# A mixture's down products with tokens on the partitions, its weights applied on the way out of PSUM, and its first units moved

### Which function is being tuned?

```python
x1 = res + o                       # o ends with the output projection, @ wo
h2 = rmsnorm(x1, ln2_w)
t = h2.reshape(-1, D)
logits = t.astype(jnp.float32) @ router_w
sig = jax.nn.sigmoid(logits)
_, topi = jax.lax.top_k(sig + router_bias, TOPK)
aff = jnp.take_along_axis(sig, topi, axis=-1)
aff = aff / jnp.sum(aff, axis=-1, keepdims=True)
combine = jnp.zeros((T, E), jnp.float32).at[jnp.arange(T)[:, None], topi].set(aff)
gate = jnp.einsum('td,edi->tei', t, wg)
up = jnp.einsum('td,edi->tei', t, wu)
act = jax.nn.silu(gate) * up
moe = jnp.einsum('te,tei,eid->td', combine.astype(t.dtype), act, wd)
return x1 + moe.reshape(B, S, D)
```

### What does the change do?

A unit's down product now takes the split act as the stationary side, 128 tokens at a time, and the 256 columns of `wd` as the moving one; every unit's product stands alone in PSUM, and VectorE adds it, times the token's weight, to the row in `x1` (`weighted_rows`). The weights' transposes, `sel0`, the matmul with it, the copies of the sum and `back` are gone. Gate and up have two banks each, and the loop over experts is unrolled. Units 0 and 1 are issued before and after the last output projection. `features1` makes only the transposed form; the rows come from transposing that (`rows1`). Slot indices are computed on VectorE alone, ahead of the table of block experts.

```diff
+        UNITS = [(0, 0), (1, 0), (0, 1), (1, 1)] + [(c, h) for c in range(2, E0) for h in range(2)]
+        NU = len(UNITS)
+
+        def gate_bank(p):
+            return [X2, X0][p % 2][:] if p else qbanks[:, 2, :]
+
+        def up_bank(p):
+            return [X3, X1][p % 2][:] if p else qbanks[:, 3, :]
+
+        def last_unit(c):
+            return max(p for p in range(NU) if UNITS[p][0] == c)
+
+        def feature_bank(t):
+            return qbanks[:, t % 4 if t < 6 else t - 6, 0:KD * P].rearrange("p (k n) -> p k n", k=KD)
+
+        def down_tile(t):
+            return qbanks[:, t // 2, (t % 2) * D:(t % 2 + 1) * D]
...
             def features1(t):
 
-                pe.wait_ge(s_x2, t + 1)
+                pe.wait_ge(s_ev, 4 * (NU - 2) + t + 1)
                 if t >= 2:
                     pe.wait_ge(s_fc, t - 1)
-                    pe.wait_ge(s_rows, t - 1)
-                b = qbanks[:, t % 2, :].rearrange("p (k n) -> p k n", n=P)
-                pe.matmul(qbanks[:, 2 + t % 2, 0:D], wbd1[:, t, :], x1[:, t, :], start=True, stop=True)
+                b = [X0, X1][t % 2][:, :].rearrange("p (k n) -> p k n", n=P)
                 for k in range(KD):
                     last = pe.matmul(b[:, k, :], x1[:, t, k * P:(k + 1) * P], wbd1[:, t, :], start=True, stop=True)
                 last.then_inc(s_fT[1], 1)
 
+            def rows1(t):
+
+                pe.wait_ge(s_fc, t + 1)
+                if t >= 2:
+                    pe.wait_ge(s_rows, t - 1)
+                for k in range(KD):
+                    last = pe.transpose([X2, X3][t % 2][:, k * P:(k + 1) * P], ft[:, t, k, :], ident[:])
+                last.then_inc(s_rT, 1)
+
             def logits1(t):
 
-                pe.wait_ge(s_fc, t + 1)
+                if t == 0:
+                    pe.wait_ge(s_ev, 4 * (NU - 1))
                 for k in range(KD):
-                    last = pe.matmul(X2[:, t * E1:(t + 1) * E1], ft[:, t, k, :], gw[:, k, :],
+                    last = pe.matmul(qbanks[:, 1, t * E1:(t + 1) * E1], ft[:, t, k, :], gw[:, k, :],
                                      start=k == 0, stop=k == KD - 1)
                 last.then_inc(s_lg[1], 1)
 
...
+            def half_product(dst, w_h, w_l, hf):
+                r = slice(hf * BANK, (hf + 1) * BANK)
                 for k in range(KD):
-                    last = pe.transpose(back_bank(t)[:, k * P:(k + 1) * P], outT[:, k, t * P:(t + 1) * P], ident[:])
-                last.then_inc(s_bk, 1)
+                    last = passes(dst, w_h[:, k, :], w_l[:, k, :], featT_h[:, k, r], featT_l[:, k, r],
+                                  k == 0, k == KD - 1)
+                return last
+
+            def gate(p):
+
+                c, hf = UNITS[p]
+                pe.wait_ge(s_wsl, c + 1)
+                pe.wait_ge(s_fTl, (hf + 1) * T // 2)
+                if p >= 3:
+                    pe.wait_ge(s_fst, p - 1)
+                half_product(gate_bank(p), wA_h[c % 2], wA_l[c % 2], hf).then_inc(s_G, 1)
+
+            def up(p):
+
+                c, hf = UNITS[p]
+                if p == 2:
+                    pe.wait_ge(s_x1, T)
+                if p >= 3:
+                    pe.wait_ge(s_act, p - 1)
+                half_product(up_bank(p), wB_h[c % 2], wB_l[c % 2], hf).then_inc(s_U, 1)
+
+            def down(p):
+
+                c, hf = UNITS[p]
+                pe.wait_ge(s_al, p + 1)
+                pe.wait_ge(s_wcl, c + 1)
+                before = [q for q in range(p) if UNITS[q][1] == hf]
+                if before:
+                    pe.wait_ge(s_ev, 4 * (before[-1] + 1))
+                elif hf:
+                    pe.wait_ge(s_sgc, 1)
+                else:
+                    pe.wait_ge(s_fTl, T)
+                for i in range(T // 2):
+                    r = slice(i * P, (i + 1) * P)
+                    last = passes(down_tile(hf * T // 2 + i), act_h[:, p % 4, r], act_l[:, p % 4, r],
+                                  wC_h[c % 2][:], wC_l[c % 2][:], True, True)
+                last.then_inc(s_D, 1)
...
+            pe.wait_ge(s_fTl, 4)
+            gate(0)
+            up(0)
             features0(4)
             features0(5)
-            pe.wait_ge(s_rwl, 1)
-            pe.wait_ge(s_ol, KV * T - 1)
-            logits(0)
             pe.wait_ge(s_ol, KV * T)
             output(0, 4, (T - 1) % 2)
             features0(T - 2)
             output(4, H, (T - 1) % 2)
-            mixture()
-            for t in range(3):
-                back(t)
+            pe.wait_ge(s_rwl, 1)
+            logits(0)
+            gate(1)
+            features0(T - 1)
+            up(1)
+            logits(1)
+            sigmoid_T(0)
+            gate(2)
+            sigmoid_T(1)
+            up(2)
+            gate(3)
+            up(3)
+            down(0)
+            gate(4)
+            up(4)
+            down(1)
+            down(2)
+            for p in range(5, NU):
+                gate(p)
+                up(p)
+                down(p - 2)
+            down(NU - 2)
+            down(NU - 1)
+
             pe.wait_ge(s_wbd[1], BT)
-            pe.wait_ge(s_mx0[1], 2)
             for t in range(T):
                 features1(t)
-                if t + 3 < T:
-                    back(t + 3)
                 if t >= 1:
+                    rows1(t - 1)
...
+            def split_c(c):
+
+                if c >= 2:
+                    act_e.wait_ge(s_D, last_unit(c - 2) + 1)
+                    act_e.wait_ge(s_wcl, c - 1)
+                nc.scalar.activation(wC_h[c % 2][:], wd_s[:, c, :], ACT.Copy).then_inc(s_wch, 1)
+
+            def silu(p):
+
+                act_e.wait_ge(s_G, p + 1)
+                if p >= 2:
+                    act_e.wait_ge(s_act, p - 1)
+                nc.scalar.activation(gate_s[:, p % 2, :], gate_bank(p), ACT.Silu).then_inc(s_fst, 1)
+
+            def high(p):
+
+                act_e.wait_ge(s_act, p + 1)
+                if p >= 4:
+                    act_e.wait_ge(s_D, p - 3)
+                nc.scalar.activation(act_h[:, p % 4, :], act[:, p % 2, :], ACT.Copy).then_inc(s_ah, 1)
 
             def run_mixture():
...
+
+                high(0)
+                sigmoid(0)
+                sigmoid(1)
+                split_c(0)
+                for p in range(2, NU):
+                    silu(p)
+                    high(p - 1)
+                    if p == 2:
+                        act_e.wait_ge(s_w0[1], 16 * 3)
+                    if p == 3:
+                        split_ab(2)
+                        split_c(1)
+                    if p >= 4 and p % 2 == 0 and p // 2 + 1 < E0:
+                        split_ab(p // 2 + 1)
+                    if p >= 5 and p % 2:
+                        split_c(p // 2)
+                high(NU - 1)
...
+            silu(0)
             features_high(4)
             features_high(5)
-            act_e.wait_ge(s_w0[0], 16 * 3)
-            split_ab(0, 0, False)
+            split_ab(1)
...
-            def first_product():
-
-                dve.wait_ge(s_fst, 1)
-                dve.wait_ge(s_U, 1)
-                V.tensor_tensor(prod[:], gate_s[:], bK[:], ALU.mult).then_inc(s_prd, 1)
+            def act_product(p):
+
+                dve.wait_ge(s_fst, p + 1)
+                dve.wait_ge(s_U, p + 1)
+                if p >= 2:
+                    dve.wait_ge(s_al, p - 1)
+                V.tensor_tensor(act[:, p % 2, :], gate_s[:, p % 2, :], up_bank(p), ALU.mult).then_inc(s_act, 1)
+
+            def weighted_rows(p):
+
+                c, hf = UNITS[p]
+                dve.wait_ge(s_D, p + 1)
+                before = [q for q in range(p) if UNITS[q][1] == hf]
+                if before:
+                    dve.wait_ge(s_ev, 4 * (before[-1] + 1))
+                else:
+                    dve.wait_ge(s_xs, (hf + 1) * T // 2)
+                for t in range(hf * T // 2, (hf + 1) * T // 2):
+                    V.scalar_tensor_tensor(x1[:, t, :], down_tile(t), comb[:, t * E0 + c:t * E0 + c + 1],
+                                           x1[:, t, :] if before else xin[:, t, :], ALU.mult, ALU.add).then_inc(s_ev, 1)
...
             def router0():
 
-                c = per_expert(comb, E0)
                 dve.wait_ge(s_sgT, 1)
-                V.tensor_copy(per_expert(sig, E0), per_expert(bV, E0))
-                choose(E0, TOPK0, rbias, bV)
-                first_product()
+                V.tensor_copy(sig[:, 0:T * E0], qbanks[:, 2, 0:T * E0]).then_inc(s_sgc, 1)
+                dve.wait_ge(s_sgc, 1)
+                choose(E0, TOPK0, rbias, sig)
+                act_product(2)
                 combine(E0, sig)
-                then(V.tensor_copy(comb3[:, :, 0:E0], c))
-                then(V.tensor_tensor(c, c, comb3[:, :, 0:E0], ALU.subtract))
-                then(V.tensor_copy(comb3[:, :, E0:2 * E0], c))
-                V.tensor_tensor(comb3[:, :, 2 * E0:3 * E0], c, comb3[:, :, E0:2 * E0], ALU.subtract).then_inc(s_cb3, 1)
-
-                dve.wait_ge(s_cz, 1)
```

(200 more changed lines are left out.)

72 lines of the change are left out of this document (18 added, 54 removed).

### What did one profiled run look like?

The page is one execution under the profiler, slowest core; times in us unless marked ns, Lnnn a source line. Parts: engine busy times, 40 slices in busy tenths (PEclk is TensorE's granted clock), DMA queues, the critical chain, the costliest instruction groups (busy, mean ns, idle before and its releaser), DMA issues.

```text
span 489.9 us, 7606 instructions
## 1 busy us (share of the span) xinstructions
PE 422.5 (86%) x2547; PEld 341.5 (70%) x2547; DVE 269.4 (55%) x632; ACT 193.3 (39%) x486; POOL 205.7 (42%) x221
## 2 busy tenths in 40 slices
PE   0688799999999999877899999987999999999800
PEld 0457589889898988764577777864677777777500
DVE  2668847475646657655533324498444444444447
ACT  3464625343434435353423332452344444444200
POOL 5684121221312121234355543034677777777400
PEclk9979899999999999998999999999899999999965
DMA  6870000000000008009994000200233333333276
GB/s 189 282 208 4 1 1 1 1 0 0 0 0 0 0 0 239 21 2 267 192 231 84 0 0 0 88 1 13 88 105 107 97 102 104 108 98 107 77 240 199
DMA packets 36841, 39.90 MB, mean 81 GB/s; under 512 B 5345, under 2 KB 31889, under 8 KB 36689
## 3 DMA queue, kind: packets, MB, share of 16 engines
q1 hardware_dynamic: 31649, 26.99, 20.0%
q0 software_dynamic: 5024, 12.59, 8.3%
q10 hardware_dynamic: 144, 0.00, 0.0%
HBM read 31.31 MB, written 8.26 MB: 81 GB/s over the span
## 4 chain that ended last, share of the span: by engine, by line
PE 73%; DVE 12%; DMA 5%; POOL 4%; issue 3%; ACT 2%; SPq 0%; POOLq 0%; DVEq 0%; ACTq 0%
PE qbanks L860 12%; PE bank L879 8%; PE bank L490 8%; PE bank L492 7%; PE bank L491 7%; PE bank L529 5%; PE qbanks L490 4%; PE qbanks L492 4%; PE qbanks L491 4%; DVE x L1832 3%; PE bank L520 3%; PE qbanks L850 2%; POOL crows L1267 2%; PE bank L869 2%; DMA wqkv<-in_L_ffn_wq 2%
## 5 line engine op out<-in xcount | busy, mean ns | idle before, releaser
L860 PE MATMUL qbanks<-w,xT 128*128 x188 | 64.9, 469 | 0.0
L1391 POOL DMA_INDIRECT expert_rows<-yb,sidx x47 | 46.4, 987 | 20.1 <-issue 10.7
L1383 POOL DMA_INDIRECT xg<-feature_rows,gidx x47 | 45.9, 976 | 15.8 <-issue 12.2
L879 PE MATMUL bank<-w_s,aT 88*128 x188 | 48.5, 379 | 1.4 <-DVE aT L1768 1.4
L1774 DVE TENSOR_TENSOR prod<-h,qbanks 128x176 f32<-128x176 f32 x47 | 15.9, 338 | 53.9 <-ACT h L1199 53.9
L879 PEld LDWEIGHTS bank<-w_s,aT 88*128 88x128 f32 x188 | 35.4, 189 | 14.1 <-issue 1.9
L1317 POOL TENSOR_TENSOR qk<-qk,rot 128x512 f32<-128x512 f32 x16 | 20.4, 1276 | 56.3 <-DVE rot L1480 56.3
L860 PEld LDWEIGHTS qbanks<-w,xT 128*128 128x128 f32 x188 | 32.6, 194 | 10.2 <-issue 0.5
L490 PE MATMUL bank<-wo_h,oT_h 128*128 128x256 f32 x128 | 37.9, 296 | 0.7 <-DVE oT_l L1608 0.7
L492 PE MATMUL bank<-wo_h,oT_l 128*128 128x256 f32 x128 | 35.8, 280 | 0.0
L491 PE MATMUL bank<-wo_l,oT_h 128*128 128x256 f32 x128 | 35.8, 279 | 0.0
(11 more groups left out here) (237 smaller groups left out, 1087.0 us busy)
## 6 DMA issues: line engine op xcount, KB each, us to landing
w<-in_L_ffn_w_routed SPq DMA_DIRECT2D x4, 1408.0 KB
back<-expert_rows SPq DMA_DIRECT2D x8, 512.0 KB, 7.4
w_s<-in_L_ffn_w_routed SPq DMA_DIRECT2D x2, 1408.0 KB
wqkv<-in_L_ffn_wq SPq DMA_DIRECT2D x4, 512.0 KB, 6.8
wo_raw<-in_L_ffn_wo SPq DMA_DIRECT2D x4, 512.0 KB, 4.6
wa<-in_L_ffn_qnorm_w SPq DMA_DIRECT2D x1, 1024.0 KB, 10.0
wg_s<-in_L_ffn_wg SPq DMA_DIRECT2D x2, 512.0 KB, 5.5
wu_s<-in_L_ffn_wu SPq DMA_DIRECT2D x2, 512.0 KB, 6.7
```

The costliest lines, as they stand in the source:

```text
L860: last = pe.matmul(qbanks[:, 2 + i % 2, 0:2 * HID], xT[i % 2][:, k, :], w13[:, k, bass.ds(e, 1), :].rearrange("p a n -> p (a n)"), start=k ...
L879: last = pe.matmul(down_bank[i % 2][:, 0:D], aT[i % 2][0:HC, k, :], w2_s[0:HC, k, bass.ds(e, 1), :].rearrange("p a n -> p (a n)"), start=k ...
L1383: nc.gpsimd.indirect_dma_start(xg[i % RING][:], None, feat[:, :], bass.IndirectOffsetOnAxis(ap=gidx[:, i:i + 1].bitcast(U32), axis=0),).th ...
L1391: nc.gpsimd.indirect_dma_start(yrows[:, :], bass.IndirectOffsetOnAxis(ap=sidx[:, i:i + 1].bitcast(U32), axis=0), yb[i % RING][:], None,).t ...
```

### How fast was the old version?

| what | us |
| --- | --- |
| median of three runs | 488.65 |
| the profiled execution: its time, its span in the trace | 491.74, 489.9 |
| busy in the span: TensorE, VectorE, ScalarE, GpSimd | 422.5, 269.4, 193.3, 205.7 |
| TensorE busy of 268 to 298 us, and its granted clock there | 30.00, 1.00 |
| TensorE busy of 221 to 240 us, and its granted clock there | 13.71, 0.91 |
| one product of VectorE, 512 columns from PSUM (L1691) | 0.688 |
| one row addition of VectorE, 256 columns from PSUM (L1811) | 0.412 |
| start of the last matmuls that mark slots (L841), first gather (L1383) | 335.12, 339.93 |

### What did the forecast say?

The prediction took TensorE to bound the kernel, busy without a gap through the first mixture. Its terms, 3.2 + 10 + 1.9 + 3.5 + 1 = 19.6 us, of which it took 18.7, gave 470 us, range 466 to 475.

### Faster or slower?

Change in run time: -3.2%.

The changed kernel took 475.74 us in the median of four runs (473.48 to 477.75), the kernel before 489.12 us in four beside it, so the medians lie 13.4 us apart. The ratio of the two kernels' runs is 0.9676, with an interval of 0.9614 to 0.9737: 15.8 us less, 12.9 to 18.9. The profiled execution took 473.48 us, its span is 471.7 us.

What follows compares the result with a forecast made beforehand.

Steps and rivals of the forecast that it cites:

- A down product in twelve matmuls of 256 columns costs no more than in six of 512: In each mixture unit on TensorE: 0.12 us per 256-column matmul, so 1.4 us a unit either way.
- The loop gives back the weight row, 3.2 us: In the first mixture's loop: the weight row with its own load, 0.25 us, saved in 13 units, 3.2 us.
- The four row additions a unit: Weighting on VectorE: four row operations of about 0.41 us beside a 0.69 us product, under 2.4 us of 4.14.
- the way in which it could have been slower: In the loop: four evictions a unit, 1.65 us, each hold TensorE, 26 us against 19, 496 us; slower 0.03.
- The start of the mixture gives 10 us: Before the old first down product: two more units of gate and up (5.5) and three downs (4.2) done, 10 us.
- The stretch at half the clock goes: At the mixture's start: a stretch at half cadence within the 20.2 us from 220.53 to 240.69, inside the 10 us.
- Transposing back and its copies, 1.9 us: Behind the first mixture: transposing back and its copies go, about 1.9 us less.
- The second layer's features, 3.5 us: Eight feature tiles, 12.0 us before: two transposes replace a four-byte 256-column product, leaving 1.05 a tile, 3.5 us less.
- The earlier gather, 1 us: Before the second layer's experts: indices without the ScalarE detour start the gather 1 us earlier.

### Why was the prediction right in direction and too large?

The forecast was 470 us, 18.7 less, with a range of 466 to 475. The changed kernel took 475.74 us in the median, a little above that range. As a share of the kernel before it is 0.9676 (0.9614 to 0.9737), 15.8 us less, which from the 488.65 us of before gives 472.8, inside the range. From the last tile's attention to the second mixture's first product the trace after is 15.48 us shorter than the one before, 134.96 to 119.48.

**The main cause** is that TensorE, which sets the pace here, no longer stands still or does extra work around the first mixture: 12.21 of these 15.48 us lie between the last tile's value matmuls and the second layer's first features (94.76 to 82.55 us). With only the order of the first units put back, that stretch took 87.26 us, 4.71 more, and waits of 2.02, 1.32 and 1.36 us returned. With only a matmul of the weight row's size put back in 14 units, it took 85.35 us, 2.80 more. Two further kernels with the changed kernel's code in this stretch took 82.58 us in it, so both differences are far beyond what it varies by. The rest was read from the trace of before and not tried alone: waits of 1.8 and 0.6 us for the product and the weights behind the router, and 1.37 us of transposing back before the first features. Added up, that leaves about 0.9 us of the 12.21 not accounted for.

**A down product in twelve matmuls of 256 columns costs no more than in six of 512.** Right: 1.42 us a unit, forecast 1.4. The Trainium skill, page "TensorE: Matmul & The Clock Gate", section "Back-to-back issue gap", gives an isolated matmul at full clock its columns at 2.4 GHz and 2.5 ns more, by estimate about 109 and 216 ns at these two sizes; the traces show 118 and 230, nearly in the same ratio, and they are what counts here. The same section's sustained spacing of about 131 ns for 512 columns does not agree with these traces, and the measured 230 decides.

**The loop gives back the weight row, 3.2 us.** The step was right and its size a little high: a unit went from 4.39 to 4.20 us, not to 4.14, which is 2.5 us over 13 units. The row put back cost 0.21 us a unit, so the loop does pay for it. The four row additions a unit did hide: no wait of TensorE in the loop ended with VectorE's products or additions, so the way in which it could have been slower, 496 us with every eviction holding TensorE, did not open.

**The start of the mixture gives 10 us.** This is the step that failed, by some 1.7 us. The 12.21 us less 2.5 for the loop and 1.4 for its end leave 8.3. The forecast counted two more units of gate and up and three downs done by the time at which the first down began before, 31.2 us after the values. The two units were there, but two downs and not three, 1.4 us short. Two waits that the forecast did not see are as long as what is missing; neither was taken away alone. Unit 0's silu now stands on ScalarE ahead of the features, behind a table load of 1.28 us, so that the features came 5.4 us after the last values and not 3.5, and a transpose waited 0.81 us for them in the middle of the projection; with the old order put back they came after 3.5 us and this wait was gone. And gate 4 waited 1.21 us for expert 2's weights, whose split on GpSimd started only when the low part of unit 2 was done; this wait stayed with the old order (1.22). The Trainium skill, page "ScalarE: Activation LUTs", section "What ACT_TABLE_LOAD costs", has about 1283 ns for a load, and this trace agrees, 1.28 us. The drain of about 1380 ns that the section adds to each switch does not show in this trace: the load began 0.02 us behind the work ahead of it, and the silu 0.01 us behind the load.

**The stretch at half the clock goes.** Counted inside the 10 us, and it did: the granted clock was 0.50 (1.2 GHz) for 226 to 229 us before, after 3.3 us in which TensorE worked for 0.60, and 1.00 (2.4 GHz) all through this part in the changed kernel. With the old order put back it was 0.57 over four microseconds behind the wait of 2.02 us, at another place than before, and cost 1.5 us there. So some 1.5 of the 4.71 us are the clock's. Both traces with the old order lost the clock once in this part and none of the four with the new one did; whether the old order loses it in every run was not shown.

**Transposing back and its copies, 1.9 us.** Right in kind, less in size: the trace of before has 1.37 us from the start of these transposes, right behind the last down product, to the first features.

**The second layer's features, 3.5 us.** The mechanism was right and the size was off: 2.52 us. A tile took 1.11 us, forecast 1.05, and a short tail of transposes and logits came behind the last. With the row product alone put back the stage took 11.17 us against 9.45, 1.72 more. The stage behind it, which the forecast did not count, gained 0.53 us and lost 0.52 again with the row product.

**The earlier gather, 1 us.** It came 1.35 us earlier and nearly all was lost at the next step: the read of the first expert's number moved behind the transposes of gathered rows, and the first expert product came 1.13 us later after the gather. With the read put ahead of the transposes again, the product followed them after 0.27 us and not 1.13; the other 0.28 us are later rows, which come at other times in each run (4.23 to 5.40 us after the first gather). Nor did all of the gain in the indices come through: they were ready 1.90 us ahead of the gather, which stood behind GpSimd's product for the shared expert. This step failed: the forecast counted a start without looking at what stands behind it.

### What carries over to other kernels?

Where one engine has no gaps in the loop, what pays is the work that it need not do there (a row of weights a unit) and the independent work that fills its waits at the entry; look for both before splitting instructions more finely. When work is pulled ahead on one engine, read the in-order queues of all the others too: here a silu ahead of features took back 0.8 us. A split of weights behind an activation cost another 1.2 us, with the old order as well. A gain at the head of a chain of waits is worth what is left at its end, so compare the event that finally starts the next stage, not the one that was moved. Before a stretch is compared between kernels, look at how it repeats in traces with the same code: here one repeated within 0.03 us and another spread over more than 1 us.

### What did the runs show of the hardware that was not expected?

Six traces, with the same work of TensorE up to the last tile's values, reach them at 206.97 to 211.32 us, and the spread is larger than most single parts of this change. TensorE's granted clock in the first 50 us is one thing that differs: 0.56 of 26 to 32 us in the kernel before and 1.00 in the changed one, 0.81 against 1.00 of 32 to 38 us the other way. That it makes up the whole spread was not shown.

A wait of TensorE does not always cost it its clock. With the old order put back, the waits of 1.32 and 1.36 us were followed by matmuls at full speed (0.23 us apart), and the one of 2.02 us by half the clock; in the kernel before it was the other way round, with waits of the same lengths at the same places. With the new order, without these three waits, the clock was 1.00 through this part in four traces of four.
